# Source rows of 24 half groups of edges are picked by one-hot products from a table in SBUF

**Profiler page.** One profiled execution on the slowest core, in us unless ns is written; L12 is line 12 of the kernel. 1 busy time (PEld: TensorE's weight loads), 2 busy tenths in 40 slices (PEclk: granted clock), 3 DMA queues, 4 the chain that ended last, 5 costly groups with the idle time before them and its releaser, 6 DMA issues. The chain is left out here.

```text
span 2452.7 us, 20099 instructions
## 1 busy us (share of the span) xinstructions
PE 985.3 (40%) x5708; PEld 434.4 (18%) x5708; DVE 1015.2 (41%) x1546; ACT 551.1 (22%) x530; POOL 1738.8 (71%) x1675
## 2 busy tenths in 40 slices
PE   5343333333333333333333333333333300577776
PEld 4111000101000000011000011010010100566662
DVE  3233322222222222223222223222223299799897
ACT  1000000000000000000000000000000098899975
POOL 7777777777777777777777777777777710688763
PEclk8655555555555555555555555555555555899998
DMA  8666455554555555554455544577754499888832
GB/s 232 158 153 163 122 125 129 122 122 122 122 122 131 129 124 121 124 122 122 124 125 125 125 121 122 153 204 202 205 122 122 105 339 389 277 295 290 275 107 105
DMA packets 247388, 398.27 MB, mean 162 GB/s; under 512 B 66782, under 2 KB 132124, under 8 KB 234736
## 3 DMA queue, kind: packets, MB, share of 16 engines
q1 hardware_dynamic: 141417, 284.10, 38.5%
q0 software_dynamic: 50048, 51.30, 11.3%
q10 hardware_dynamic: 55819, 61.63, 9.3%
HBM read 292.33 MB, written 104.56 MB: 162 GB/s over the span
## 5 line engine op out<-in xcount | busy, mean ns | idle before, releaser
L401 POOL DMA_INDIRECT rows<-p_table,src_idx x1496 | 1411.5, 943 | 456.0 <-issue 456.0
L450 PE MATMUL xg_ps<-ident,rows 128*128 128x128 f32 x564 | 246.3, 465 | 951.6 <-DMA rows<-p_table,src_idx 945.5
L577 ACT ACTIVATE z_sb<-z_ps 128x512 f32<-128x512 f32 x196 | 116.7, 596 | 1756.0 <-PE z_ps L474 1700.8
L727 DVE TENSOR_TENSOR z_sb<-z_sb,xg_ps 128x512 f32<-128x512 f32 x141 | 96.9, 687 | 984.7 <-PE xg_ps L450 956.3
L474 PE MATMUL z_ps<-into_z,with_w 128*64 128x512 f32 (+1 forms) x784 | 380.2, 1072 | 4.8 <-DMA into_z<-e_main 4.8
L450 PEld LDWEIGHTS xg_ps<-ident,rows 128*128 128x128 f32 x564 | 97.7, 186 | 1284.7 <-DMA rows<-p_table,src_idx 1041.1
L1044 POOL TENSOR_TENSOR h_buf<-h_buf,s_all 128x1536 f32<-128x1536 f32 x66 | 223.3, 3428 | 59.5 <-ACT h_buf L1015 59.5
L699 DVE TENSOR_TENSOR into_z<-d_in,node_ps 84x1024 f32<-84x1024 f32 x196 | 235.1, 1200 | 36.2 <-DMA d_in<-dst_f 36.2
L450 PE MATMUL q_ps<-ident,rows 128*128 128x128 f32 x186 | 75.7, 458 | 231.2 <-DMA rows<-p_table,src_idx 227.6
L729 DVE BATCH_NORM_STATS2 stats<-z_sb 128x512 f32 (+1 forms) x196 | 135.7, 692 | 56.8 <-DVEq L724 29.7
L1055 PE MATMUL sum_ps<-near,h_rows 128*64 128x76 f32 x3128 | 119.4, 233 | 63.5 <-DVE agg L1109 59.8
(11 more groups left out here) (150 smaller groups left out, 730.2 us busy)
## 6 DMA issues: line engine op xcount, KB each, us to landing
s_all<-edge_mem SPq DMA_DIRECT2D x102, 768.0 KB, 6.9
d_in<-dst_f SPq DMA_DIRECT2D x97, 672.0 KB
edge_mem<-z_sb ACTq DMA_DIRECT2D x97, 512.0 KB, 5.0
into_z<-e_main SPq DMA_DIRECT2D x98, 336.0 KB
near<-near_mem SPq DMA_DIRECT2D x65, 456.0 KB, 4.3
near_mem<-near_one SPq DMA_DIRECT2D x97, 304.0 KB, 3.2
rows<-p_table,src_idx POOLq DMA_INDIRECT x1496, 3.9
agg<-edge_mem SPq DMA_DIRECT2D x8, 768.0 KB, 7.7
```

The costliest lines, as they stand in the source:

```text
L401: gp.indirect_dma_start(out=to[0:size.tile, t, h, :], out_offset=None, in_=table, in_offset=bass.IndirectOffsetOnAxis(ap=which, axis=0)).t ...
L450: mm = pe.transpose(xg_ps[s][:, t * size.tile:(t + 1) * size.tile], rows[s][0:size.tile, t, :, :].rearrange("p h f -> p (h f)"), ident[0:s ...
L577: act.activation(z_sb[s][:, 0:size.half], z_ps[s % 2][:, 0:size.half], ACT.Copy).then_inc(e_copied, 1)
L727: v.tensor_tensor(z, z, xg_ps[s][:, part], ALU.add).then_inc(z_copied, 1)
```

**Timings so far.**

| | us |
|---|---|
| median of 3 runs | 2452.39 (2450.55 to 2453.24) |
| the profiled execution: its own time | 2454.61 |
| the profiled execution: span | 2452.7 |
| busy: PE / DVE / ACT / POOL | 985.3 / 1015.2 / 551.1 / 1738.8 |
| GB/s over the span | 162 |

**Reference program.**

```python
total_edge = concatenate([node_feats[src], node_feats[dst], edge_feats], axis=-1)
nbr_filter = sigmoid(_bn(total_edge @ W1.T + b1, g1, bt1))     # _bn: over all edges
nbr_core = softplus(_bn(nbr_filter, g2, bt2))
agg = segment_sum(nbr_filter * nbr_core, dst, num_segments=N_NODES)
out = _layernorm(x + node_feats + _bn(agg, g3, bt3))           # node_feats is x
```

**Modification.** 24 half groups no longer have their source rows gathered. Their node numbers are spread over all partitions. Partition p holds the 98 nodes from 98p on, of which VectorE marks the one partition that holds the edge's node (`one_of_p`, `pick`). For each of 49 pairs of nodes, TensorE multiplies the marks with the projected rows in SBUF (`product`), and VectorE keeps the columns whose node is in the pair (`take`). A second product with `fold` sums the kept parts into the half's 64 partitions (`add_kept`). Two such steps stand behind each transposition of groups 24 to 173. VectorE's loop over groups is unrolled on this path, the turned rows use two banks instead of four from group 20 on, and 13 of the 20 fetches for the next stage start later.

```diff
@@ -46,6 +46,52 @@
...
+NODES_OF_P = N_PAD // P
+PAIRS_OF_P = NODES_OF_P // 2
+MADE = 24
+MADE_FROM = 24
+A_GAP = 2
+A_GROUP = A_GAP * TILES
+PLACE_AT, PICK_AT = 40, 30
+A_HALF = PAIRS_OF_P + 1
+PRODUCTS = MADE * A_HALF
+TWO_BANKS_FROM = 20
+SHARED_GATHERS = 16
+def at_product(n):
+    if n == 0:
+        return 0, None
+    half, i = divmod(n - 1, A_HALF)
+    if half == MADE - 1:
+        return half, i
+    if i == PLACE_AT:
+        return half + 1, None
+    return half, i - (i > PLACE_AT)
+def product_of(k):
+    half, i = divmod(k, PAIRS_OF_P)
+    return 1 + half * A_HALF + i + (i >= PLACE_AT and half < MADE - 1)
+def used_in(half):
+    return MADE_FROM + -(-(product_of(min((half + 1) * PAIRS_OF_P + 1, MADE * PAIRS_OF_P - 1)) + 1 + (half == MADE - 1) * A_GROUP) // A_GROUP)
+MADE_IN = {used_in(half): half for half in range(MADE)}
 class Halves:
...
@@ -199,6 +245,12 @@
             w_both = sb("w_both", [P, 2, P])
             w_q, w_rows = w_both[:, 0], w_both[:, 1]
             stats = sb("stats", [P, GROUPS + 1, 6])
+            first_node = sb("first_node", [P, P])
+            next_node = sb("next_node", [P, 1])
+            second = sb("second", [P, 1])
+            spare = [agg[:, n * HALF:(n + 1) * HALF] for n in range(12)]
+            src_int, src_row, one_of_p, place = [b.bitcast(I32) for b in spare[0:2]], spare[2:4], spare[4:6], spare[6:8]
+            above, kept = spare[8], spare[9:12]
             x_in = [agg[:, n * PAIRS * P:(n + 1) * PAIRS * P].rearrange("p (b w) -> p b w", b=PAIRS) for n in range(BLOCKS)]
             in_sums, in_slots = agg[:, BLOCKS * PAIRS * P:], s_all[:, 7:].rearrange("p s k w -> p (s k w)")
...
@@ -237,6 +289,8 @@
             both_ps = [bank.rearrange("p (b k w) -> p b k w", b=2, k=2) for bank in
                        (q_ps[0][:].rearrange("p b w -> p (b w)"), q_ps[1][:].rearrange("p b w -> p (b w)"), z_ps[0][:], z_ps[1][:])]
             xg_ps.append(q_ps[0][:].rearrange("p b w -> p (b w)"))
+            two_nodes_ps = [xg_ps[2][:], xg_ps[3]]
+            made_ps = q_ps[1][:].rearrange("p b w -> p (b w)")
             pair = q_ps[0][:, 0, :]
...
@@ -265,10 +319,23 @@
             aggr, paired, rooted, bn1_steps = sem("aggr"), sem("paired"), sem("rooted"), sem("bn1_steps")
             R_SLOT, R_TURN = GROUPS % S, GROUPS // S
             FETCH_AT = (GROUPS // S * S - 32) // 2
+            FETCHES = [*range(EARLY, EARLY + 7), *range(EARLY), *range(EARLY + 7, EARLY + C_SLOTS)]
+            FETCHES_BEFORE, LATE_AT = 7, 91
+            SRC_AT = [(MADE_FROM + (half - 1) * A_HALF // A_GROUP) // 2 for half in range(MADE)]
             COUNTED = GROUPS // S * S - S
             summary = stats[:, COUNTED - 1, 3:6]
             late_stats = stats[:].rearrange("p g k -> p (g k)")[:, COUNTED * 6 - 3:]
             summed_up = sem("summed_up")
+            row_in, ROWS_IN = tiles_in, 2 * 16
+            picked, PICKED = places_made, 2
+            offered, OFFERED = projected, BLOCKS * B_PARTS
+            taken, TAKEN = v_copied, 2 * BLOCKS
+            steps, STEPS = prep, 13
+            half_made, HALVES_MADE = lows, 1
+            def xg_bank(g, s, general):
+                return xg_ps[s if general or (isinstance(g, int) and g < TWO_BANKS_FROM) else s % 2]
             def is_ahead(g):
...
@@ -334,10 +402,27 @@
                         skip_runtime_bounds_check_because="the bases are clipped to this range where they are made")
                     return bases
+                def src_of(half):
+                    after(sp, picked, PICKED + half - 1 if half > 1 else 0)
+                    at = (used_in(half) * 2 + half % 2) * HALF
+                    sp.dma_start(src_int[half % 2], src_rows[:, at:at + HALF].partition_broadcast(P)).then_inc(row_in, 16)
                 def load(j, s, bases, general):
-                    if isinstance(j, int) and FETCH_AT <= j and 2 * (j - FETCH_AT) < EARLY + C_SLOTS:
+                    if isinstance(j, int) and FETCH_AT <= j and 2 * (j - FETCH_AT) < FETCHES_BEFORE:
                         fetch_ahead(2 * (j - FETCH_AT))
-                        fetch_ahead(2 * (j - FETCH_AT) + 1)
+                        if 2 * (j - FETCH_AT) + 1 < FETCHES_BEFORE:
+                            fetch_ahead(2 * (j - FETCH_AT) + 1)
+                    if isinstance(j, int) and LATE_AT <= j and FETCHES_BEFORE + 2 * (j - LATE_AT) < EARLY + C_SLOTS:
+                        if j == LATE_AT and not general:
+                            sp.wait_ge(half_made, HALVES_MADE + MADE)
+                        for n in range(2):
+                            if FETCHES_BEFORE + 2 * (j - LATE_AT) + n < EARLY + C_SLOTS:
+                                fetch_ahead(FETCHES_BEFORE + 2 * (j - LATE_AT) + n)
+                    if not general:
+                        for half in range(MADE):
+                            if SRC_AT[half] == j:
+                                src_of(half)
                     spread_dst(j)
                     if not isinstance(j, int) or j >= 2:
...
@@ -415,11 +500,28 @@
                 gp.wait_ge(src_in, 16)
                 for g in range(X_GROUPS):
                     gather(g, FULL, x)
+                gp.iota(first_node[:], [[0, P]], base=0, channel_multiplier=NODES_OF_P, allow_small_or_imprecise_dtypes=True).then_inc(made, 1)
+                gp.iota(next_node[:], [[0, 1]], base=NODES_OF_P, channel_multiplier=NODES_OF_P, allow_small_or_imprecise_dtypes=True).then_inc(made, 1)
                 gp.wait_ge(p_stored, 16 * BLOCKS)
-                for g in range(X_GROUPS, GROUPS):
+                for g in range(X_GROUPS, SHARED_GATHERS):
                     gather(g, FULL, p_table)
-                gp.wait_ge(w_in2, (4 + S) * 16)
-                gather(GROUPS, RAGGED, p_table)
+                def all_groups(general):
+                    for g in range(SHARED_GATHERS, GROUPS):
+                        if g in MADE_IN and not general:
+                            gather(g, FULL, p_table, (1 - MADE_IN[g] % 2,))
+                        else:
+                            gather(g, FULL, p_table)
+                    gp.wait_ge(w_in2, (4 + S) * 16)
+                    gather(GROUPS, RAGGED, p_table)
+                gp.wait_ge(flag_set, 1)
+                spread = gp.value_load(flag[:], min_val=0, max_val=1)
+                with gp.If(spread > 0):
+                    all_groups(True)
+                with gp.Else():
+                    all_groups(False)
+                gp.nop()
             @blk.tensor
...
@@ -439,17 +541,57 @@
...
+                def turn(g, s, turns, size, general):
                     lists = turns - (0 if isinstance(g, int) and g < S else 1)
+                    bank = xg_bank(g, s, general)
                     if isinstance(g, int) and g < X_GROUPS + S:
                         pe.wait_ge(xg_ready, X_GROUPS)
+                    elif general or g < TWO_BANKS_FROM:
+                        pe.wait_ge(z_copied, g - S + 1)
                     else:
-                        pe.wait_ge(z_copied, g - S + 1)
+                        pe.wait_ge(z_copied, g - 1)
                     for t in range(size.tiles):
-                        pe.wait_ge(tile_in[s][t], lists * 2 * 16 + 2 * 16)
-                        mm = pe.transpose(xg_ps[s][:, t * size.tile:(t + 1) * size.tile],
+                        gathers = lists * 2 + 2
+                        if not general:
+                            gathers -= sum(g - i * S in MADE_IN for i in range(g // S + 1))
+                        pe.wait_ge(tile_in[s][t], gathers * 16)
+                        mm = pe.transpose(bank[:, t * size.tile:(t + 1) * size.tile],
                                           rows[s][0:size.tile, t, :, :].rearrange("p h f -> p (h f)"), ident[0:size.tile, 0:size.tile])
-                    mm.then_inc(turned, 1)
+                        if t == size.tiles - 1:
+                            mm.then_inc(turned, 1)
+                        if not general and size is FULL and g >= MADE_FROM:
+                            for n in range(A_GAP):
+                                product((g - MADE_FROM) * A_GROUP + t * A_GAP + n)
+                def product(n):
+                    if n >= PRODUCTS + A_GAP:
+                        return
+                    if n >= PRODUCTS:
+                        add_kept(MADE * PAIRS_OF_P - 2 + n - PRODUCTS)
+                        return
+                    half, i = at_product(n)
+                    if n >= 2:
+                        pe.wait_ge(taken, TAKEN + n - 1)
+                    if i is None:
+                        pe.wait_ge(picked, PICKED + half + 1)
+                        pe.matmul(two_nodes_ps[n % 2], first_node[:], one_of_p[half % 2], start=True, stop=True).then_inc(offered, 1)
+                    else:
+                        block, b = divmod(i, PAIRS)
+                        pe.matmul(two_nodes_ps[n % 2], both_out[block][:, b, 1], one_of_p[half % 2], start=True, stop=True).then_inc(offered, 1)
```

(96 more changed lines are left out.)

**Predicted.** TensorE was taken to bound the 150 changed groups at 13.8 + 1.8 = 15.6 us against 10.0, adding 150 × (15.6 − 10.0) = 840 us, to 3,290 us. The prediction was 3,270 us, between 2,880 and 3,480.

**After the run.** The edit cost 44.4% of the run time.

| | before | after |
|---|---|---|
| median, us | 2452.81 | 3539.4 |
| lowest to highest of 4 runs, us | 2450.55 to 2453.31 | 3538.11 to 3543.07 |
| span of the profiled execution, us | 2452.7 | 3538.2 |
| busy: PE / DVE / POOL, us | 985.3 / 1015.2 / 1738.8 | 3048.8 / 1879.0 / 1650.2 |

The kernel is 1.4435 times as slow, 95% interval 1.441 to 1.446, or 1,087 us longer. The direction was as forecast, the time lies above the range.

A forecast was written before the change was run, and what follows sets the result against it.

The forecast's parts named there:

- Gathers set the pace before: GpSimd's gathers limit groups to about 10 us each; taking away 96 of 1,496 saves 96 × 1.25 = 120 us.
- VectorE fits: In each of 150 groups, eight added VectorE operations at 0.69 us bring it to about 8.8 us, below today's 10.
- stalls on VectorE: Slow-side risk in the added steps: stalls on VectorE's handshakes would work against the cheaper case; no size given.
- The clock rises: TensorE's clock in the changed groups goes from 0.50 to full, halving its old 3.5 us a group to 1.8.
- The price of one product: On TensorE, back-to-back float32 products of 512 columns cost about 0.86 us each; sixteen make 13.8 us a group.
- A lone folding product costs as much as a wide one: A 64-row folding product standing alone between two wide products on TensorE is priced at 0.86 us too.
- The hedge that it might cost half: If a lone folding product costs half, a group takes 12.2 us and the end is near 2,780 us.
- The way to the other side: Overlapping products cost half, TensorE needs 8.7 us a group, gathers stay the limit: 2,350 us; chance of faster 0.09.

**Why the prediction missed its range though the mechanism held.**

**The cause.** The change adds 16 float32 products of 512 columns to each of 150 groups: eight table products, which multiply the marks with the projected rows, and eight folding products, which sum what VectorE kept. They take TensorE 16.0 us a group, with its old work 17.4, where the gathers had allowed 10. With 48 of every 49 folding products left out the kernel takes 2410.0 instead of 3539.4 us, so 1,129 us hung on half of the added products, 0.98 us on each. With VectorE's operation cut from 512 to 64 columns it takes 3541.1 us, so the exchange with VectorE does not set the pace. With the products gone altogether and the gathers still saved it takes 2335.1 us. So the added work costs 1,204 us, and the saved gathers give 118 back.

**Gathers set the pace before: right.** A gather started every 1.25 us, eight to a group; 96 fewer were forecast at 120 us and measured at 117.9.

**VectorE fits: right.** VectorE's operation was priced at 0.69 us and took 0.68 to 0.69; its work for a group was forecast at 8.8 us and came to 8.6 (297 us of 600, at 17.4 a group). The forecast also named stalls on VectorE as a risk on the slow side. They played no part: with the operation cut to 64 columns the time stayed, 3541.1 against 3539.4 us.

**The clock rises: right.** The records show 0.50 (1.2 GHz) where TensorE was busy 3.5 of 10 us, and 1.00 (2.4 GHz) where it is busy without a gap; the old 3.5 us of the group shrank to about 1.5 (17.58 − 16.04), where 1.8 was forecast. The Trainium skill, "TensorE: Matmul & The Clock Gate", section "What's actually happening", gives the same two levels, and by its account the faster one comes with sustained work; the trace agrees, with 1.00 where TensorE was busy throughout and 0.50 where it was not.

**The price of one product: wrong, and this is the step that failed.** "Back to back a product of 512 columns costs about 0.86 us" was measured at 0.95 and 1.06 us for table products and 1.00 for folding ones. I had subtracted one record's length, 0.58 us, from the 1.0 us of a lone product and so found how far its two records lie apart. That is the distance to the next product only at best. The kernel before had shown both cases: its variance and centring products of 500 columns alternate, their starts 0.84 us apart in one stretch and 0.93 to 0.94 in the next, both at a granted clock near 1.00 (start us, us, line):

```profile
2419.59 1.00 PE L1307 MATMUL y_ps<-joined,centre_x 128*128 128x500 f32 x2
2420.43 1.00 PE L1298 MATMUL var_ps<-square,average 128*128 128x500 f32 x2
2422.08 1.10 PE L1307 MATMUL y_ps<-joined,centre_x 128*128 128x500 f32 x2 [0.65 <-DVE y L1367]
2423.02 1.00 PE L1298 MATMUL var_ps<-square,average 128*128 128x500 f32 x2
2423.95 1.10 PE L1307 MATMUL y_ps<-joined,centre_x 128*128 128x500 f32 x2
```

With 256 columns instead of 512 the same products took 0.52 to 0.63 us. So a product costs 0.43 us for every 256 columns, plus, in this order of products, 0.10 to 0.20 us that do not shrink. I had left out this fixed part: 4.01 us for four products instead of 3.44, or 2.3 us a group, 340 us over 150 groups. The better gain from the clock gives about 0.26 × 150 = 40 back, and the last 21 groups, whose rows were partly gathered ahead, 31. The forecast also counted sixteen products for every group, where 24 groups have one folding product fewer: another 24. Its sum of 3,290 with these four terms is 3,535 us, beside 3,539 measured.

The column part agrees with the Trainium skill: by "FP8 and Floating Point Precision", section "TensorE Precision Notes", true float32 takes four passes through the array, and by "TensorE: Matmul & The Clock Gate", section "Step-by-step: what each phase is for", one column enters in each cycle. Four passes of 256 columns at 2.4 GHz make 0.427 us, an estimate from these two pages, beside the measured 0.43.

**A lone folding product costs as much as a wide one: right.** The hedge that it might cost half pulled the prediction down to 3,270 and the range's lower end with it; it measured 1.00 us beside 0.95 and 1.06. The comparison of records behind this step was weaker than it looks, as the 1,075 ns of the 64-row record were taken at a granted clock of 0.50 and the 913 ns of the 128-row one at a mean of about 0.64 (from 87 to 135 us, where those records lie); in the changed kernel, both at full clock, the records last 618 ns beside 594 and 645. A group's two `z` products, one for each 64 rows and side by side, added only 0.86 us together.

**The way to the other side: did not come.** It had products overlap so that each costs half of 0.86 us, and the kernel at 2,350 us. In the stretches read, no added product of 512 columns took less than 0.85 us from its start to the next. What does turn the kernel faster is half the number of products: with one behind each transposition and 12 half groups it takes 2394.75 us, 0.977 of the time before. TensorE is then busy 584 of 600 us, and the gathers keep their old pace.

**What the fixed part hangs on: narrowed down, not settled.** With the folding products left out, a table product followed by a transposition took 0.85 us, and one followed by another table product 0.97. The PSUM bank is not the cause, since with one product behind each transposition the bank that had shown 1.06 us took 0.96. Nor is it how late VectorE's result comes: with VectorE's operation at 0.22 us instead of 0.69 the distances stayed at 0.96, 1.00 and 1.06 us. Nor does it need the change between 64 and 128 output rows, since products with 128 rows alone showed 0.84 and 0.93 us in the kernel before. What goes with it in the traces is the weight load. In the quick stretch of the kernel before, the load began 0.42 us ahead of its product, which started at 2419.59; in the changed kernel the load and its product, at 1504.57, begin together:

```profile
2419.17 0.19 PEld L1307 LDWEIGHTS y_ps<-joined,centre_x 128*128 128x128 f32 x1 [0.23 <-issue]
...
1504.57 0.30 PEld L581 LDWEIGHTS q_ps<-agg,s_all 128*128 128x128 f32 x2 [0.81 <-issue]
```

The table product of 0.85 us had its load 0.31 us ahead, and the transposition after it 0.42; the one of 0.97 had its load at its own start. No run changed the loads alone, so this is a reading and not a shown cause, and why the loads come late stays open.

**What to carry to other kernels.**

Work moved off the slowest engine is free only up to the slack of the engine that takes it: work out that slack a group, at the clock it will have when full, and size the move to it. Here 8 products a group fitted (2394.75 us, faster than the 2451.3 beside it) and 16 did not, and there the added work cost ten times what the saved gathers gave (1,204 against 118 us). Price back-to-back products by the distance of their starts in a trace, not by record lengths, and look for stretches where the weight loads do and do not run ahead; expect a part that does not shrink with the columns. Then check whether half the amount fits before giving up the idea.

**What the runs showed of the hardware that was not expected.**

A float32 product costs more than its columns when products alternate. At full clock the columns of a product of 512 account for 0.86 us (twice the difference of 0.43 us for 256). From its start to the start of what followed it, a product took:

- 0.85 us as a table product between a table product and a transposition;
- 0.95 to 0.97 us as a table product after a transposition, with another product following;
- 1.00 us as a folding product after a table product, with a table product or a transposition following;
- 1.06 us as a table product between two folding products.

Over the 16 added products of a group the difference to 0.86 us each is 2.3 us of 17.4. In these traces the weight loads began 0.3 to 0.4 us ahead where nothing was added, and at the product's own start for the product of 1.06 us.
